# Attention slot table of a language-model tower: high value halves in one copy at slot 19, and eight other entries moved

**Profile.** One profiled execution on the slowest core, in us unless ns is written; L12 is line 12 of the kernel. 1 busy time (PEld: TensorE's weight loads), 2 busy tenths in 40 slices (PEclk: granted clock), 3 DMA queues, 4 the chain that ended last, 5 costly groups with the idle time before them and its releaser, 6 DMA issues. The chain is left out here.

```text
span 1064.8 us, 23861 instructions
## 1 busy us (share of the span) xinstructions
PE 852.9 (80%) x9133; PEld 608.3 (57%) x9133; DVE 665.7 (63%) x1011; ACT 535.7 (50%) x1183; POOL 599.1 (56%) x568
## 2 busy tenths in 40 slices
PE   1367696888888888888888888887419999999995
PEld 1133464556565665665665655664317777777773
DVE  5556585877779679679679679555763333333332
ACT  2115555657566666566566666667512333333331
POOL 6115565668578678678687687667022444333331
PEclk9678796999999999999999999899559999999998
DMA  4324333354434444344444344322696222222221
GB/s 148 99 81 130 112 92 108 98 140 121 128 113 133 114 122 134 113 124 133 111 125 134 101 136 124 104 71 89 242 401 242 41 41 45 46 42 41 41 36 20
DMA packets 82924, 119.08 MB, mean 112 GB/s; under 512 B 7840, under 2 KB 66336, under 8 KB 81664
## 3 DMA queue, kind: packets, MB, share of 16 engines
q1 hardware_dynamic: 74560, 105.22, 31.9%
q0 software_dynamic: 8256, 12.33, 6.4%
HBM read 73.29 MB, written 44.17 MB: 110 GB/s over the span
## 5 line engine op out<-in xcount | busy, mean ns | idle before, releaser
L375 POOL TENSOR_TENSOR probs<-p,probs 128x512 f16<-128x512 f32 (+3 forms) x384 | 387.5, 1026 | 199.6 <-ACT probs L426 193.9
L425 ACT ACTIVATE p<-st 128x512 f32<-128x512 f32 (+3 forms) x384 | 193.0, 503 | 205.7 <-PE st L569 124.4
L707 DVE TENSOR_REDUCE mx<-pair 128x2 f32<-128x1024 f32 (+1 forms) x192 | 181.3, 953 | 94.3 <-PE pair L547 90.5
L426 ACT ACTIVATE probs<-st 128x512 f16<-128x512 f32 (+3 forms) x384 | 194.4, 508 | 0.0
L564 PE MATMUL st<-stack 128*128 128x512 f16 (+3 forms) x384 | 130.8, 341 | 48.0 <-ACT probs L426 47.5
L544 PE MATMUL pair<-stack 128*128 128x512 f16 (+3 forms) x384 | 108.4, 346 | 55.1 <-DVE v L695 19.5
L1113 PE MATMUL bank<-w_experts,x_halves 128*128 x936 | 148.3, 316 | 0.7 <-ACT x_halves L997 0.7
L966 POOL DMA_INDIRECT out<-work,slot_token x39 | 61.6, 1579 | 154.6 <-DVE work L1265 154.6
L584 PEld LDWEIGHTS ctx<-v,probs 128*128 128x128 f16 x3456 | 127.5, 100 | 24.1 <-issue 6.3
L584 PE MATMUL ctx<-v,probs 128*128 128x65 f16 x3456 | 137.4, 197 | 3.9 <-DVE v L695 2.0
L566 PE MATMUL st<-aug 65*128 65x512 f16 (+3 forms) x384 | 130.5, 340 | 0.0
(11 more groups left out here) (148 smaller groups left out, 1296.0 us busy)
## 6 DMA issues: line engine op xcount, KB each, us to landing
part<-wexp SPq DMA_DIRECT2D x64, 272.0 KB, 3.3
w_split<-part SPq DMA_DIRECT2D x64, 272.0 KB, 2.6
w_experts<-w_split SPq DMA_DIRECT2D x8, 2176.0 KB, 19.2
qk_rows<-high SPq DMA_DIRECT2D x32, 256.0 KB, 2.4
qk_rows<-low SPq DMA_DIRECT2D x32, 256.0 KB, 2.5
stack<-qk_rows SPq DMA_DIRECT2D x32, 256.0 KB, 3.6
stack<-qk_rows SPq DMA_DIRECT2D x64, 128.0 KB, 3.5
aug<-qk_rows SPq DMA_DIRECT2D x32, 256.0 KB, 4.4
```

The costliest lines, as they stand in the source:

```text
L375: nc.gpsimd.tensor_tensor(p16[1][:, s // NPC, c:c + w], p32[:, s % RING, 0:w], p16[0][:, s // NPC, c:c + w], ALU.subtract).then_inc(plo_do ...
L425: nc.scalar.activation(p32[:, s % RING, 0:w], st_ps[s % 2][:, 0:w], ACT.Exp)
L426: nc.scalar.activation(p16[0][:, s // NPC, c:c + w], st_ps[s % 2][:, 0:w], ACT.Exp).then_inc(st_free, 1)
L707: nc.vector.reduce_max(mx[:, :, hf].rearrange("p (h q) -> p h q", h=2)[:, :, qt], pair_ps[PAIR["max", n, i] % 2][:, :, 0:w], AX.X).then_in ...
```

**Old kernel.**

- time, median of 3 (lowest, highest): 1071.66 us (1066.69, 1071.85)
- profiled execution: its own time, its span: 1066.57 us, 1064.8 us
- granted TensorE clock, mean of the span: 0.915
- busy: TensorE matmul, VectorE, GpSimd, ScalarE: 80%, 63%, 56%, 50%

**Task.**

```python
qkv = einsum('bsh,hf->bsf', layernorm(h), wqkv).reshape(b, s, 3, H, D)
q, k, v = qkv[:, :, 0], qkv[:, :, 1], qkv[:, :, 2]
q, k = rope(q, pos) / sqrt(D), rope(k, pos)
probs = softmax(einsum('bqhd,bkhd->bhqk', q, k) + causal)
ctx = einsum('bhqk,bkhd->bqhd', probs, v).reshape(b, s, H * D)
h = h + einsum('bsf,fh->bsh', ctx, wo)
```

**Patch.** The high half of the values is taken in one ScalarE instruction of 128x1024 in slot 19, where the projection is, in place of two of 128x512 in slots 20 and 21; VectorE waits for one signal. By slots of the unit in which they run: row maxima transpose and copy 19 to 18, maximum piece 6 from 8 to 7, maximum piece 9 from 12 to 14, the first rotary sum 7 to 6, the values of query tile 6 of the first head 15 to 14, the normalization behind them 17 to 18, weight piece 1 from 12 and 13 to 11 and 12, the low half of weight piece 3 from slot 2 (26) to slot 3 (27).

```diff
-SUM_AT = (-41, -34)
+SUM_AT = (-42, -34)
-MAX_AT = {-28: 0, -25: 1, -24: 2, -23: 3, -21: 4, -19: 5, -16: 6, -15: 7, -14: 8, -12: 9, -9: 10, -8: 11}
-NEGATE_AT, ROWS_AT = -7, -5
-V_AT, VHIGH_AT, VLOW_AT = -5, (-4, -3), -2
-VALUES_AT = {6: (0, (0, 1, 2, 3)), 12: (0, (4,)), 13: (0, (5,)), 15: (0, (6,)), 16: (0, (7,)),
-             21: (1, (0, 1, 2, 3)), 23: (1, (4,)), 24: (1, (5,)), 25: (1, (6,)), 26: (1, (7,))}
-NORMAL_AT = {7: (0, 0), 17: (0, 1), 22: (1, 0), 27: (1, 1)}
+MAX_AT = {-28: 0, -25: 1, -24: 2, -23: 3, -21: 4, -19: 5, -17: 6, -15: 7, -14: 8, -10: 9, -9: 10, -8: 11}
+NEGATE_AT, ROWS_AT = -7, -6
+V_AT, VHIGH_AT, VLOW_AT = -5, -5, -2
+VALUES_AT = {6: (0, (0, 1, 2, 3)), 12: (0, (4,)), 13: (0, (5,)), 14: (0, (6,)), 16: (0, (7,)), 21: (1, (0, 1, 2, 3)), 23: (1, (4,)), 24: (1, (5,)), 25: (1, (6,)), 26: (1, (7,))}
+NORMAL_AT = {7: (0, 0), 18: (0, 1), 22: (1, 0), 27: (1, 1)}
-PART_HIGH_AT = {6: 0, 12: 1, 18: 2, 25: 3}
-PART_LOW_AT = {7: 0, 13: 1, 19: 2, 26: 3}
+PART_HIGH_AT = {6: 0, 11: 1, 18: 2, 25: 3}
+PART_LOW_AT = {7: 0, 12: 1, 19: 2, 27: 3}
...
-            def value_high(n, f):
+            def value_high(n):
                 act.wait_ge(v_ready, n + 1)
-                source = pair_ps[PAIR["v", n, 0] % 2][:, f, :].rearrange("p (t h d) -> p t h d", t=4, h=2)
-                nc.scalar.activation(v[:, 0, n % 2, 4 * f:4 * f + 4, :, 0:D], source, ACT.Copy).then_inc(vhi_ready, 1)
+                source = pair_ps[PAIR["v", n, 0] % 2][:, :, :].rearrange("p f (t h d) -> p (f t) h d", t=4, h=2)
+                nc.scalar.activation(v[:, 0, n % 2, :, :, 0:D], source, ACT.Copy).then_inc(vhi_ready, 1)
...
-                for f in range(2):
-                    if unit_at(g, VHIGH_AT[f]) is not None:
-                        value_high(unit_at(g, VHIGH_AT[f]), f)
+                if unit_at(g, VHIGH_AT) is not None:
+                    value_high(unit_at(g, VHIGH_AT))
...
             def value_low(n):
-                dve.wait_ge(vhi_ready, 2 * n + 2)
+                dve.wait_ge(vhi_ready, n + 1)
```

**Effect.** New time over old: 0.957, so faster.

| | before | after |
|---|---|---|
| time, median (lowest, highest) | 1070.51 us (1066.69, 1071.85) | 1024.08 us (1022.69, 1024.89) |
| profiled execution: time, span | 1066.57, 1064.8 us | 1022.69, 1021.0 us |
| mean granted TensorE clock | 0.915 | 0.923 |

The change is faster: 0.957 of the time before, 95% interval 0.9542 to 0.9599, or 46 us less. The forecast was 1061 us (1049 to 1076).

The account below looks back on a forecast made before the run. No engine was full; waits passing between engines set the end, TensorE nearest the limit at 80% busy. Copy gain 16 us less 3 gave 13, of which 11 was taken: 1061 us, 80% range 1049 to 1076.

Parts of the forecast that it names:

- the value copy holds up TensorE at the end of each unit: End of every unit: VectorE waits 2.2 us for ScalarE's second half copy, then TensorE 1.4 us for VectorE's subtraction.
- the copy is worth about 1.0 us for each unit: Low half done near 429.7 us, TensorE's 1.4 us wait gone, slot 21's exponentials 0.3 us later; net 16 us over 16 units.
- the single copy of 128x1024 costs about 1.06 us: Slot 19: the whole copy fits ScalarE's 1.28 us idle time and ends near 428.4 instead of 430.5 us.
- the maxima row one slot earlier costs 0.2 us for each unit: TensorE waits over 1.1 us at the transpose, mostly hidden by its 1.18 us wait for exponentials; charged 0.2 us per unit.
- the other moves are worth about nothing: All moved entries besides the value copy and maxima row: worth about nothing in sum.
- the gain would partly turn into waits of GpSimd: Some gain becomes waits of GpSimd's subtractions, so 11 us is taken of the estimated 13 us.
- The way to 1080 us: ScalarE held in slot 19 delays slot 20 by 0.7 us and the maxima transpose stalls the scores: 0.5 us more per unit.

**Why the forecast of 1061 us was too small a gain.**

The main cause of the measured 46 us is the place of the value copy: its second half used to stand behind the exponentials of slot 21, so that the values' low half came late and TensorE waited for it. With that copy alone made whole in slot 19 the kernel took 1049.5 us for 1069.9; with everything else in place and the two copies in slots 20 and 21, it took 1054.2 us for 1024.1. So the copy is worth 20 us by itself and 30 us with the others. Three terms of the sum failed: the copy, put at 16 us, gave these 20 to 30 us; the row of maxima, charged with a loss of 3 us, gave 2 us alone and 15 us behind the copy; and the other moves, put at nothing, gave 16 us alone and 11 us as the last step.

**That the value copy holds up TensorE at the end of each unit (24 slots, 16 units in all): right.** VectorE waited 2.2 us for the second copy and TensorE 1.4 us for VectorE in each of nine middle units before; both waits are gone after, and both are back when the two copies are put back.

**That the copy is worth about 1.0 us for each unit, 16 us in all: right in kind, too small.** This term failed in the sum. It charged the exponentials of slot 21 with ending 0.3 us later. They did not: counted from the end of the projection as the trace gives it (427.17 us before, 403.88 us after), they end 2.88 us behind it before (430.05) and 2.81 us after (406.69), since the copy of 1.03 us mostly fills a pause and takes a half copy out from before them. So TensorE goes on 1.63 us sooner in the unit shown (5.89 us for 7.52 from the projection to the next maximum piece), not 1.0. In nine middle units slots 19 to 23 became 2.5 us shorter with the copy alone; what of this is beyond the 1.63 us is not taken apart. All of it was given back in slot 1 by a load that no longer landed in time (2.8 us more there), which the forecast did not have either. Nor was the gain the same in all 16 units, as the forecast had it: with the copy alone these nine units became 0.35 us shorter each, and the first five 13.8 us in all (217.6 us for 231.4). Why it shows so strongly in the first five was not taken apart. It is with the other entries in place that the copy gives about 2 us in each middle unit (37.69 us for 39.64).

**That the single copy of 128x1024 costs about 1.06 us and starts in ScalarE's pause: right.** It took 1.03 us. That it is one instruction is worth nothing that can be told: two copies both in slot 19 took 1022.6 us, and one copy in slot 20 took 1025.9 us. Only the half copy in slot 21 had been too late. VectorE may wait for the copy; TensorE must not wait for VectorE.

**That the maxima row one slot earlier costs 0.2 us for each unit: failed.** The forecast looked at TensorE's waits alone, and those did grow (1.1 to 1.6 us) at no cost, as it said. It did not follow the row further, to ScalarE's small copy and the DMA that SyncE issues behind it. Alone the move was worth 2 us (1067.6 for 1069.9), but behind the value copy 15 us (1034.7 for 1049.5), and taken out of the changed kernel it cost 7 us (1031.4 for 1024.1). The reason is a wait in slot 1. The load of a weight piece stands in SyncE's program behind the DMA of the row, the store of the rotary low half and the loads that follow it. With the row in slot 18, behind the value copy, the row's DMA was issued 1.7 us earlier in the unit, the load 2.1 us earlier, and ScalarE's copy of the piece came 2.1 us earlier (means over nine units); ScalarE's waits for such pieces in 360 us fell from 28.0 to 10.7 us. In the kernel before, where slots 19 to 23 take 2.5 us longer, the load was issued 1.84 us ahead of slot 0's second exponential and was mostly in time (3.9 us of waits in nine units). The Trainium skill (DMA: Bandwidth & Descriptors, section "Anatomy of one DMA — SWDGE (gpsimd) path") says that a DMA's semaphore wait takes place on the issuing sequencer, ahead of dispatch. By that, one late semaphore holds up every later issue of the engine. The trace agrees for SyncE: with the value copy alone it waited up to 3.8 us for the row (28.6 us in nine units), and the store of the rotary low half, made by 454.95 us, was issued at 457.98 us, right behind the row's DMA (456.47 us, 1.47 us long). With the row one slot earlier that wait was 1.5 us at the longest.

**That the other moves are worth about nothing: failed.** Alone they gave 16 us (1053.7 for 1069.9), and on top of copy and row 11 us (1024.1 for 1034.7). Alone, 10.7 us lay in the first five units and 5.3 us in the nine behind them. One of ScalarE's two waits for the rotary sum in each unit went, but the sum of these waits only fell from 12.4 to 11.8 us in nine units, so this alone does not explain the gain. A list of seven small moves was set to zero without a row read for any of them. The share of each remains open.

**That the gain would partly turn into waits of GpSimd: not seen.** In nine units of the changed kernel (335 us) GpSimd waited 68.0 us for ScalarE, in nine units before (360 us) 91.9 us.

**The way to 1080 us did not occur.** The copy in slot 19 put the first exponentials of slot 20 about 0.4 us later, not 0.7 us, and stopped nothing. In the trace before they start 0.53 us behind the projection's end, and after, 0.96 us.

**TensorE's clock, which the forecast left out, carries some 10 us at most.** Behind pauses of TensorE the granted clock fell to its half level (1.2 of 2.4 GHz) for some 3 us, 12 times in units 3 to 13 before, and 7 times in the same units after; over units 0 to 2 it was 0.86 before and 0.90 after. TensorE's work is the same, and its busy time, which holds what a slower clock adds to the matmuls, fell by 10 us (852.9 to 842.8 us); that is the estimate of the most it can have given directly. In the changed kernel a unit with such a stretch took 37.9 to 38.4 us and one without 36.4 or 36.8 us. But with the copy in slot 20 there was none in units 3 to 13 (granted clock 1.00 in 335 us, TensorE 295.3 us busy for 303.9), these units took 37.4 to 37.8 us, and over units 5 to 13 the mean was 37.5 us for 37.7: of nearly 9 us less busy time of TensorE some 2 us came out, the rest went into waits. Its first five units took 218.6 us for 211.7, and the kernel as a whole was not faster, 1025.9 us for 1024.1. So the count of such stretches does not decide the time.

The three steps in one order sum up: 1069.9, copy 1049.5, row 1034.7, the rest 1024.1.

**What to carry to other kernels.**

In a loop where every engine goes through the slots in order, price a moved entry by the whole chain that it starts, into the program of the engine that issues the DMAs and the load that stands behind it there, not by the wait of one engine; a move worth 2 us alone can be worth 15 us once a neighbour has made the loop faster. When a wait is taken away, ask which load was just in time for the old pace. A small move is not worth zero because no wait was read for it: seven of them together gave 16 us here. A result that another engine needs must not have its last piece behind unrelated work of a later slot; whether it is one instruction or two matters much less.

**What the runs showed of the hardware.**

ScalarE copied 128x1024 from PSUM (f32 to f16) in 1.03 us, and two copies of 128x512 back to back in the first unit took 1.09 us, so that joining them saves 0.06 us; the two kernels that differ only in this, 1022.6 and 1024.1 us, cannot be told apart.

TensorE's half-clock stretches are not tied to one place of the loop. Before, 8 of the 12 came at the turn to the next unit (one of them at 433 to 437 us, granted clock 0.57, behind the 1.41 us wait for the value subtraction), and 4 at slots 17 to 19. After, all 7 came at slots 17 to 19 (one at 437 to 441 us, 0.57 again, behind a wait of 1.14 us at the transpose of the maxima and one of 0.64 us behind it). The kernel whose middle ran at full clock throughout was not faster for it (1025.9 us for 1024.1).

The Trainium skill (Perfetto Trace Analysis, section "Tensor Engine Instruction (MATMUL, LD_WEIGHTS)") notes that ACT, DVE and GPSIMD "are strict FIFO". The trace agrees for ScalarE: the second half copy had its input from 427.2 us on, and started at 429.89 us, behind the exponentials that stood ahead of it.
